# Graph layer: fetching the last row of every 128-row gather by a plain transfer from SyncE

### What does this kernel compute?

```python
w   = silu(rbf @ We1 + be1) @ We2 + be2            # one row of 128 per edge
m   = w * (h[src] @ Wlin)                          # h[src]: a gather of node rows
agg = segment_sum(m, dst, num_segments=nodes)
out = silu(agg @ Wn1 + bn1) @ Wn2 + bn2
y   = layernorm(x + h + out)                       # with h = x
```

### What does the change do?

Every gather fetches rows 0 to 126 of its tile. For the row of partition 127, SyncE loads the index from `idx_sb` into a register and issues a plain transfer of that row from the table. The product on VectorE waits for both. SyncE's waits ahead of a chunk's load now go by registers that count up, and one on the index list is new; the rows of a chunk are issued behind the load of the next but one chunk's slot.

```diff
--- before.py
+++ after.py
@@ -30,6 +30,7 @@
 CHUNK = 4
 BODY = 8
 WIN = 128
+ROW0 = P - 1
 ROWS = 4
 SPLIT_AT = 3
 XLOADS = 7
@@ -158,6 +159,7 @@
         rbf_loaded = [sem("rbf_loaded0"), sem("rbf_loaded1")]
         idx_loaded = [sem("idx_loaded0"), sem("idx_loaded1")]
         gathered = [sem(f"gathered{i}") for i in range(BODY)]
+        last_rows = [sem(f"last_rows{i}") for i in range(BODY)]
         h1_ready = sem("h1_ready")
         silu_done = sem("silu_done")
         w_ready = sem("w_ready")
@@ -300,20 +302,57 @@
             for b_sb, b in ((be1_sb, be1), (bn1_sb, bn1)):
                 sp.dma_start(b_sb[:, :], b.rearrange("(h a) -> h a", a=1)).then_inc(weights_loaded, 16)
             load_chunk(1, 1)
+
+            def fetch_last_rows(c, half, supers=CHUNK, fresh=False):
+                first = c * CHUNK - (BODY - 1)
+                for j in range(supers):
+                    slot = half * CHUNK + j
+                    for t in range(TILES):
+                        row = sp.value_load(idx_sb[ROW0:P, half, j * TILES + t:j * TILES + t + 1],
+                                            min_val=0, max_val=NPAD - 1)
+                        if not fresh and t == 0:
+                            sp.wait_ge(msg_ready, first + j)
+                        sp.dma_start(hl_src[ROW0:P, slot, t * H:(t + 1) * H],
+                                     hl_table[bass.ds(row, 1), :]).then_inc(last_rows[slot], 16)
+
             sp.dma_start(x_sb[:, :], x_rows).then_inc(x_loaded, 16)
+
+            rows_in = sp.alloc_register("rows_in")
+            sp.reg_mov(rows_in, 0)
+            products = sp.alloc_register("products")
+            sp.reg_mov(products, 0)
+            lists = [sp.alloc_register("lists0"), sp.alloc_register("lists1")]
+            sp.reg_mov(lists[0], 16)
+            sp.reg_mov(lists[1], 0)
 
             def next_chunk(it, half):
                 c = it * 2 + half
+                if half == 0:
+                    sp.reg_add(rows_in, rows_in, 16 * TILES)
+                sp.reg_add(products, products, CHUNK)
+                sp.reg_add(lists[1 - half], lists[1 - half], 16)
                 for j in range(CHUNK):
-                    sp.wait_ge(gathered[half * CHUNK + j], it * (16 * TILES))
-                sp.wait_ge(h1_ready, c * CHUNK - CHUNK)
+                    sp.wait_ge(gathered[half * CHUNK + j], rows_in)
+                sp.wait_ge(idx_loaded[1 - half], lists[1 - half])
+                sp.wait_ge(h1_ready, products)
                 load_chunk(c, half)
 
-            with sp.Fori(1, LOOPS) as it:
+            sp.wait_ge(table_stored, 16 * NGRP)
+            sp.wait_ge(idx_loaded[0], 16)
+            fetch_last_rows(0, 0, fresh=True)
+            next_chunk(1, 0)
+            fetch_last_rows(1, 1, fresh=True)
+            next_chunk(1, 1)
+            fetch_last_rows(2, 0)
+            with sp.Fori(2, LOOPS) as it:
                 next_chunk(it, 0)
+                fetch_last_rows(it * 2 - 1, 1)
                 next_chunk(it, 1)
-            if TAIL:
-                next_chunk(LOOPS, 0)
+                fetch_last_rows(it * 2, 0)
+            next_chunk(LOOPS, 0)
+            fetch_last_rows(LOOPS * 2 - 1, 1)
+            sp.wait_ge(idx_loaded[0], (LOOPS + 1) * 16)
+            fetch_last_rows(LOOPS * 2, 0, TAIL)
 
             def second():
                 sp.wait_ge(added, NSUP)
@@ -341,9 +380,9 @@
             loads2 = pool.alloc_register("loads2")
             pool.reg_mov(loads2, 0)
 
-            def gather(slot_tile, out_slot, t, done):
+            def gather(slot_tile, out_slot, t, done, rows=P):
                 pool.indirect_dma_start(
-                    hl_src[:, out_slot, t * H:(t + 1) * H], None, hl_table[:, :],
+                    hl_src[0:rows, out_slot, t * H:(t + 1) * H], None, hl_table[:, :],
                     bass.IndirectOffsetOnAxis(ap=slot_tile, axis=0)).then_inc(done, 16)
 
             def step(it, j):
@@ -357,7 +396,7 @@
                     pool.wait_ge(msg_ready, rows_used)
                 for t in range(TILES):
                     col = (j % CHUNK) * TILES + t
-                    gather(idx_sb[:, slot, col:col + 1], j, t, gathered[j])
+                    gather(idx_sb[0:ROW0, slot, col:col + 1], j, t, gathered[j], ROW0)
             run(pool, step)
 
             def second():
@@ -619,6 +658,7 @@
 
                 dve.wait_ge(w_ready, n + 1)
                 dve.wait_ge(gathered[j], turn(it, j, BODY) * 16 * TILES)
+                dve.wait_ge(last_rows[j], turn(it, j, BODY) * 16 * TILES)
                 dve.tensor_tensor(msg_sb[:, place, :], w_ps[place][:, :], hl_src[:, j, :],
                                   ALU.mult).then_inc(msg_ready, 1)
                 if not at_first(it, j, 1):
```

### Where does the old version spend its time?

The page is one execution under the profiler, slowest core; times in us unless marked ns, Lnnn a source line. Parts: engine busy times, 40 slices in busy tenths (PEclk is TensorE's granted clock), DMA queues, the critical chain, the costliest instruction groups (busy, mean ns, idle before and its releaser), DMA issues.

```text
span 2059.2 us, 27377 instructions
## 1 busy us (share of the span) xinstructions
PE 1724.6 (84%) x7894; PEld 1135.5 (55%) x7894; DVE 690.8 (34%) x1389; ACT 313.0 (15%) x462; POOL 1530.9 (74%) x1619
## 2 busy tenths in 40 slices
PE   6887898788878898788888888889888888887986
PEld 4555565455555565455555555556555555554654
DVE  3533333333333333333333333343333333334432
ACT  1111111111111211111111111121111111112211
POOL 5777777777777777777777777777777777777774
PEclk7988878988889788988889888888888889889886
DMA  7232222223232332323223232233223223232321
GB/s 272 73 84 73 83 75 83 83 73 84 73 83 76 97 84 73 83 74 84 80 76 84 74 83 73 84 95 84 83 73 85 74 83 83 74 84 75 103 76 48
DMA packets 86200, 174.10 MB, mean 85 GB/s; under 512 B 42838, under 2 KB 43996, under 8 KB 86044
## 3 DMA queue, kind: packets, MB, share of 16 engines
q0 software_dynamic: 51584, 105.75, 20.3%
q1 hardware_dynamic: 33292, 64.73, 9.3%
q10 hardware_dynamic: 1296, 3.28, 0.4%
HBM read 167.21 MB, written 6.42 MB: 84 GB/s over the span
## 4 chain that ended last, share of the span: by engine, by line
POOL 57%; issue 22%; PE 16%; DVE 2%; POOLq 1%; DMA 1%; ACT 1%; DVEq 0%; ACTq 0%; SPq 0%
POOL hl_src L345 57%; PE w_ps L452 4%; PE agg_ps L473 4%; PE h_ps L461 4%; PE w_ps L450 1%; PE node_ps L514 1%; DVE stats L649 1%; DMA hl_src<-hl_table,idx_sb 1%; POOLq L354 0%; DVE hl_y L644 0%; ACT hl_y L407 0%; PE w_ps L439 0%; POOLq L357 0%; PE node_ps L452 0%; DVE msg_sb L622 0%
## 5 line engine op out<-in xcount | busy, mean ns | idle before, releaser
L345 POOL DMA_INDIRECT hl_src<-hl_table,idx_sb x1612 | 1525.0, 946 | 506.5 <-issue 489.5
L473 PE MATMUL agg_ps<-onehot,msg_sb 128*128 128x128 f32 x3224 | 538.6, 321 | 295.5 <-issue 237.9
L622 DVE TENSOR_TENSOR msg_sb<-w_ps,hl_src 128x512 f32<-128x512 f32 x403 | 278.5, 691 | 1190.5 <-DMA hl_src<-hl_table,idx_sb 1084.1
L473 PEld LDWEIGHTS agg_ps<-onehot,msg_sb 128*128 128x128 f32 x3224 | 485.7, 231 | 332.6 <-issue 315.7
L461 PE MATMUL h_ps<-rbf_sb,We_sb 64*128 64x512 f32 x806 | 535.8, 749 | 15.4 <-DVE split_rows L576 12.8
L452 PE MATMUL w_ps<-We_sb,h_sb 128*128 128x128 f32 x3224 | 547.3, 321 | 0.0
L390 ACT ACTIVATE h_sb<-h_ps,be_sb 128x512 f32<-128x512 f32 x403 | 276.9, 687 | 1658.2 <-PE h_ps L461 1658.1
L452 PEld LDWEIGHTS w_ps<-We_sb,h_sb 128*128 128x128 f32 x3224 | 461.5, 221 | 109.7 <-issue 109.7
L591 DVE TENSOR_TENSOR onehot<-const_ps,rel 128x512 f32<-128x512 f32 x403 | 274.4, 681 | 14.1 <-issue 13.9
L450 PEld LDWEIGHTS w_ps<-split_rows,ones 3*128 3x128 bf16 x403 | 37.3, 93 | 369.4 <-issue 369.4
L461 PEld LDWEIGHTS h_ps<-rbf_sb,We_sb 64*128 64x128 f32 x806 | 137.0, 212 | 74.6 <-issue 32.0
(11 more groups left out here) (52 smaller groups left out, 86.7 us busy)
## 6 DMA issues: line engine op xcount, KB each, us to landing
rbf_sb<-in_rbfT SPq DMA_DIRECT2D x101, 512.0 KB, 3.6
hl_src<-hl_table,idx_sb POOLq DMA_INDIRECT x1612, 2.5
xT_h2T<-in_xT SPq DMA_DIRECT2D x7, 448.0 KB, 6.0
x_sb<-in_x_rows SPq DMA_DIRECT2D x1, 3136.0 KB, 12.5
hl_table<-hl_y SPq DMA_DIRECT2D x12, 256.0 KB, 2.8
out<-hl_y ACTq DMA_DIRECT2D x4, 512.0 KB, 3.1
idx_sb<-in_srcT SPq DMA_DIRECT2D x101, 8.0 KB
dst_i<-in_dstT SPq DMA_DIRECT2D x1, 806.0 KB, 5.3
```

The lines of the kernel that those rows point to most:

```text
L345: pool.indirect_dma_start(hl_src[:, out_slot, t * H:(t + 1) * H], None, hl_table[:, :], bass.IndirectOffsetOnAxis(ap=slot_tile, axis=0)).t ...
L473: last = pe.matmul(ps, msg_sb[:, place, t * H:(t + 1) * H], onehot[:, place, t * WIN:(t + 1) * WIN], start=(t == 0), stop=(t == TILES - 1))
L622: dve.tensor_tensor(msg_sb[:, place, :], w_ps[place][:, :], hl_src[:, j, :], ALU.mult).then_inc(msg_ready, 1)
```

### How fast was the old version?

| | |
|---|---|
| time before | 2062.66 us, median of 2 runs (2062.29 to 2063.04) |
| profiled execution, span | 2059.2 us |
| GpSimd (POOL) busy | 1530.9 us, 74% |
| TensorE (PE) busy | 1724.6 us, 84% |
| VectorE (DVE) busy | 690.8 us, 34% |
| ScalarE (ACT) busy | 313.0 us, 15% |
| shares of the chain that ended last | POOL 57%, issue 22%, PE 16% |

### What happened to the run time?

The edit cost 125.5% of the run time.

The changed kernel took 4650.22 us (median of 2 runs, 4650.05 to 4650.38) against 2062.66 us: a ratio of 2.2545, 95% interval 2.2507 to 2.2583. That is 2,588 us more.

What follows compares the result with a forecast made beforehand. GpSimd's gather issue was taken to bound the kernel, with SyncE narrowly keeping pace and buffers absorbing late rows. 2,063 minus 0 to 12 gave about 2,055 us, 8 in 10 between 1,810 and 2,420 us.

Steps and rivals of the forecast that it cites:

- What bounds the kernel: On GpSimd, 1,612 gathers, each busy 946 ns with about 0.30 us of issue between, take 2,015 of the 2,059 us span.
- the cost of the shorter gather: On GpSimd, one row less of 128 saves 7.4 ns a gather, 12 us in all, if proportional to rows; nothing if fixed.
- The rival that the prediction named: On the DMA engines, all 127-row gathers go to one, 4.15 us each, 6,700 us in all; dearer gather's chance 0.24.
- dearer gathers: Each gather costs more than before, through one DMA engine or grown GpSimd work; chance 0.24.
- SyncE's pace: SyncE takes 0.85 to 1.1 us a row, 15 to 19 us a chunk, within GpSimd's 20 us for 16 gathers.
- a register operation or two: On SyncE, work for each row beside register load and issue, included in the estimate of 0.85 to 1.1 us a row.
- other way to be slower: SyncE at 1.4 us a row falls behind the gathers and makes 2,410 us; chance 0.13.

### Why was the prediction wrong?

The prediction was 2,055 us, no change, with a range of 1,810 to 2,420 us; the kernel took 4,650 us.

**What bounds the kernel was right.** GpSimd issues 1,612 gathers without a pause, before and after, and the time follows the cost of one. In the trace before, a gather kept GpSimd busy for 946 ns with a gap of 0.30 us ahead of it; after, for 2,549 ns with the same gap.

**The main cause: a gather of 127 rows costs GpSimd 2.7 times one of 128.** With the 127-row gather alone, and no row fetched by SyncE, the kernel took 4648.9 us, the changed kernel's time. 1,612 x (2,549 - 946) ns = 2,584 us accounts for the loss of 2,588 us. 127 has no divisor up to 16 but 1. Its rows went in one chain of 16 packets, 2.96 us long in the first gather, where the 128 rows of a gather before went in 16 packets of eight rows that overlapped, within 0.54 us. GpSimd's time for a gather grew with the rows of one part, from 0.946 us at eight to 2.549 us at 127.

**The step that failed first** was the cost of the shorter gather: the prediction took it as either fixed or proportional to all rows, between 0 and 12 us gained. It is neither. With eight counts in one kernel, 112 and 64 rows took 0.927 and 0.900 us, 126 and 120 took 0.98, 124 took 1.284, and 113 and 127 took 2.356 and 2.560. What counts, in these eight, is the rows of one part when the count is split into as many equal parts, up to 16, as divide it: 0.836 us + 13.5 ns a row of a part, from 8 rows (128 / 16) at a median of 0.944 us and 127 rows (127 / 1) at 2.549 us, gives all eight within 40 ns. 127 and 113 are primes, so all their rows are one part.

**The rival that the prediction named was the right one with the wrong price.** It saw that 127 rows might go to one engine, and priced the transfers: 4.15 us of packet time a gather if always the same engine had them (6,700 us), and nothing if the engines took turns. Both prices are for the engines that move the rows. The cost was paid ahead of them, in GpSimd's own time for issuing the gather: the first 127-row gather of a run took 2.72 us and ended 1 us before the first packet of its queue started. The landing did get longer, from 2.5 to 7.4 us after the issue, but eight steps of buffers hide that, and GpSimd's idle time ahead of its gathers stayed at 0.3 us each. The packets with rows took 3.4 us a gather and 5,500 us in all, more than the span of 4,649 us, so they did not all go through one engine one after another; which engine had which gather, no run shows. The prediction left open that GpSimd's work might grow, gave dearer gathers a chance of 0.24, and put no size on that growth; its range ended at 2,420 us.

**The second step that failed was SyncE's pace,** hidden behind the first. The prediction had a row at 0.85 to 1.1 us and a chunk at 15 to 19 us, just inside the 20 us of 16 gathers. With the row transfers alone, beside whole gathers, a row took 1.26 us, a chunk 21.8 us, and the kernel 2268.55 us against 2062.34 us, SyncE holding 63% of the chain. The estimate was a load of 304 to 480 ns, 0.52 us from one issue to the next, and so at most 0.1 us for a register operation or two. The load had a median of 503 ns in that run (634 ns in the changed kernel), above both values; the check that the loaded value lies within its bounds took 152 and 18 ns and the address 37 and 29 ns, 0.24 us together. That leaves 0.52 us of the 1.26 for the issue, as estimated, so the register operations were the term that was most too small, and the load was at the top of its range. So the prediction's other way to be slower, SyncE falling behind, would have come true by itself, 10% slower, though at 1.26 us a row and not at the 1.4 us that it named. In the changed kernel SyncE's rows cost nothing, because 16 slow gathers take 45.6 us (16 x 2.85), and SyncE waits about 20 us per chunk for them.

### What carries over to other kernels?

Price the issue of a gather by the rows of one part, when the count is split into the most equal parts up to 16, and not by all its rows. For the eight counts tried here, 0.836 us + 13.5 ns a row of a part came within 40 ns: 112 rows were cheaper than 128 (0.927 us against 0.950), and 113 and 127 cost 2.5 and 2.7 times as much (2.356 and 2.560 us). Before work moves from a bound engine to another, add up the other's whole pitch for one piece (here load, bounds, address and issue, 1.26 us) against the beat that it has to keep (1.25 us): being an engine that only waits today is no proof that it keeps up.

### What did the runs show of the hardware?

- A gather of 127 rows made 272 packets and 72.7 KB, of them 240 packets of 32 or 28 bytes, against 32 packets and 65.6 KB for 128 rows, none of them of those sizes.
- The granted TensorE clock fell with the slower beat: 0.846 of full speed before, 0.748 with the rows alone, 0.706 with eight counts, 0.510 in the changed kernel. These are means of two levels, the only ones in the traces: full speed (1.00 from 1024 to 1030 us of the kernel before) and half (0.50 from 2000 to 3000 us of the changed kernel). In the changed kernel TensorE stood idle for 1,922 us ahead of the sums of the messages, against 296 us before, while VectorE's product waited for the gathered rows. The same matmuls took 1724.6 us busy before and 2680.4 us after, as here, before and after, with 321 and 437 ns for one:

```profile
L452 PE MATMUL w_ps<-We_sb,h_sb 128*128 128x128 f32 x3224 | 547.3, 321 | 0.0
...
L491 PE MATMUL w_ps<-We_sb,h_sb 128*128 128x128 f32 x3224 | 826.8, 437 | 0.0
```

TensorE's longer busy time is a consequence of the slow gathers and not a cause: it had 4,649 us of span for 2,680 us of work, and none of GpSimd's waits in the changed kernel is for TensorE.
